# New step orders on all engines of a gated delta rule and mixture-of-experts layer

**Profiler page.** One profiled execution on the slowest core, in us unless ns is written; L12 is line 12 of the kernel. 1 busy time (PEld: TensorE's weight loads), 2 busy tenths in 40 slices (PEclk: granted clock), 3 DMA queues, 4 the chain that ended last, 5 costly groups with the idle time before them and its releaser, 6 DMA issues. The chain is left out here.

```text
span 533.6 us, 22871 instructions; the slowest of 8 cores (516.7 to 533.6 us)
## 1 busy us (share of the span) xinstructions
PE 476.2 (89%) x9388; PEld 333.0 (62%) x9388; DVE 356.2 (67%) x995; ACT 346.7 (65%) x834; POOL 69.2 (13%) x138
## 2 busy tenths in 40 slices
PE   3566899989999998989998999999979988999897
PEld 2223566656666666666666666666656666676686
DVE  2645568868888886865886889787768886233200
ACT  2185567949797877774977797777767883345100
POOL 2020202020303030302030303020203020000000
PEclk9879569979999998986998899798999998789999
DMA  5213030303031211110312031111150000000000
GB/s 115 65 25 92 4 95 8 101 4 100 6 101 27 77 45 60 44 59 6 103 32 79 9 101 45 36 44 33 45 182 8 4 8 4 10 1 5 20 10 11
DMA packets 25706, 24.34 MB, mean 46 GB/s; under 512 B 14979, under 2 KB 20451, under 8 KB 25603
## 3 DMA queue, kind: packets, MB, share of 16 engines
q1 hardware_dynamic: 25603, 22.87, 15.6%
HBM read 21.49 MB, written 0.29 MB: 41 GB/s over the span
## 5 line engine op out<-in xcount | busy, mean ns | idle before, releaser
L1187 DVE TENSOR_TENSOR KB<-KB,tree 128x256 f32<-128x256 f32 (+1 forms) x112 | 48.9, 437 | 18.1 <-PE pair_p L595 10.9
L445 POOL TENSOR_TENSOR f_fix<-f_series,f_pos 128x512 f32<-128x512 f32 x16 | 20.3, 1269 | 305.9 <-DVE f_series L1125 305.9
L1198 DVE TENSOR_TENSOR KQ<-KQ,tree 128x384 f32<-128x384 f32 x96 | 52.0, 542 | 0.0
L455 POOL TENSOR_TENSOR tree<-tree 128x384 f32<-128x384 f32 (+2 forms) x96 | 43.0, 448 | 50.9 <-ACT tree L885 44.7
L966 ACT ACTIVATE X<-solve_p 128x64 f32<-128x64 f32 (+1 forms) x96 | 24.4, 255 | 30.9 <-PE solve_p L648 28.3
L546 PE MATMUL fv_p<-xnT,weights 128*128 128x512 f32 x64 | 41.6, 739 | 1.4 <-DVE f_series L1125 1.4
L648 PE MATMUL solve_p<-T,pairT 32*32 32x16 f32 x2048 | 32.3, 187 | 8.8 <-issue 8.3
L936 ACT ACTIVATE pairT<-pair_p 128x64 f32<-128x64 f32 x64 | 14.6, 228 | 37.3 <-PE pair_p L595 36.6
L1111 DVE SCALAR_TENSOR_TENSOR acc_k<-proj,par,acc_k 128x511 f32<-128x511 f32 (+2 forms) x48 | 35.9, 749 | 3.7 <-ACT acc_k L836 1.0
L595 PE MATMUL pair_p<-KQ,KB 128*32 128x16 f32 (+1 forms) x2048 | 33.4, 200 | 4.5 <-issue 3.8
L648 PEld LDWEIGHTS solve_p<-T,pairT 32*32 32x32 f32 x2048 | 25.1, 114 | 18.9 <-issue 13.2
(11 more groups left out here) (199 smaller groups left out, 1129.5 us busy)
## 6 DMA issues: line engine op xcount, KB each, us to landing
weights<-in_wh SPq DMA_DIRECT2D x16, 512.0 KB, 3.6
betaT<-beta_scratch SPq DMA_DIRECT2D x16, 256.0 KB, 4.0
wo_s<-in_wo SPq DMA_DIRECT2D x4, 512.0 KB, 6.9
gate_w<-in_gate_t SPq DMA_DIRECT2D x4, 440.0 KB, 4.7
up_w<-in_up_t SPq DMA_DIRECT2D x4, 440.0 KB, 5.4
down_w<-in_down_t SPq DMA_DIRECT2D x3, 512.0 KB, 5.1
AqT<-Aq_blocks SPq DMA_DIRECT2D x64, 8.0 KB, 3.2
V_tok<-in_x SPq DMA_DIRECT2D x1, 512.0 KB, 4.2
```

The costliest lines, as they stand in the source:

```text
L455: pool.tensor_tensor(decays(n, l + 1).unsqueeze(2), of[:, :, 0:1], of[:, :, 1:2], ALU.mult).then_inc(s.tree_step, 1)
L1187: dve.tensor_tensor(early, early, of[:, 0:last // (2 * L), 1:2].broadcast_to([P, last // (2 * L), L]), ALU.mult).then_inc(s.decay_step, 1)
L1198: dve.tensor_tensor(late, late, of[:, :, 0:1].broadcast_to([P, (KQT * P - first) // (2 * L), L]), ALU.mult).then_inc(s.decay_step, 1)
```

**Starting point.**

| | us |
|---|---|
| time, median of 3 runs | 537.27 |
| lowest and highest run | 536.09, 540.53 |
| profiled execution: span of its slowest core | 533.6 |
| profiled execution: spans of the eight cores | 516.7 to 533.6 |
| TensorE busy | 476.2 (89%) |
| VectorE busy | 356.2 (67%) |
| ScalarE busy | 346.7 (65%) |

**Reference program.**

```python
x = hidden_states                      # (4, 512, 256)
xn = layernorm(x)
q, k, v = silu(conv4(l2norm(xn @ Wq))), silu(conv4(l2norm(xn @ Wk))), silu(conv4(xn @ Wv))  # 16 heads of 128
beta = sigmoid(xn @ Wb)
g = -exp(A_log) * softplus(xn @ Wfa @ Wfb + dt_bias)
for t in range(512):                   # per sequence and head; S is 128 x 128
    S = S * exp(g[t])[:, None]
    err = v[t] - k[t] @ S
    S = S + beta[t] * outer(k[t], err)
    o[t] = (q[t] * D ** -0.5) @ S
s = (rmsnorm(o) * rms_scale * sigmoid(xn @ Wga @ Wgb)) @ Wo
scores = softmax(xn @ Wr.T)            # the router: 8 experts, the 2 largest kept
w = keep_top2(scores)
f = sum_e w[e] * (silu(xn @ Wg[e].T) * (xn @ Wu[e].T)) @ Wd[e].T + shared_expert(xn)
out = x + s * silu(f)
```

**Patch.** The table of each engine becomes three: an opening and an ending that name each step with its head (`state.0:15`), and a repeating table that is run for 11 slots. The router's block becomes single steps: on TensorE `logits` comes first and `route_turn` after `pairs.0:0`; on ScalarE `route_exp` stands third and `route_copy` far behind; on VectorE the router's steps stay first, next to each other. The number and the shapes of the operations, the buffers and the semaphores are as before. GpSimd (f_sum and the decay tree) and the DMA queue (loads and spreads) have tables in three parts too. The diff, with part of the tables left out:

```diff
--- before.py
+++ after.py
@@ -49,31 +49,129 @@
+PE_OPENING = """
+    logits:0 f_proj:0 q_proj:0 k_proj.0:0 q_sum:0 k_proj.1:0 k_sum:0 v_proj.0:0 v_proj.1:0 gate_proj:0
...
 PE_ORDER = """
-    chunk_gate.0@1 state.0@0 pairs.0@1 q_proj@2 rest.1@0 pairs.1@1 err.1@0 x.1@1 state.1@0 chunk_up.0@1
-    pairs.2@1 update.1@1 q_sum@2 rest.2@0 x.2@1 pairs.3@1 err.2@0 update.2@1 chunk_up.1@1 k_sum@2
-    state.2@0 pairs.4@1 chunk_up.2@1 x.3@1 v_proj.0@2 update.3@1 v_proj.1@2 rest.3@0 chunk_weight.0@1
-    x.4@1 pairs.5@1 chunk_weight.1@1 err.3@0 update.4@1 out.2@0 chunk_weight.2@1 out.3@0 x.5@1 pairs.6@1
-    update.5@1 chunk_gate.1@2 gate_proj@2 out_sum@0 x.6@1 k_proj.0@3 chunk_gate.2@2 update.6@1 turn_kb@1
-    k_proj.1@3 turn_v@2 err.0@1 query_pairs@2 f_proj@3"""
+    v_proj.0@1 rest.3@-1 update.3@0 v_proj.1@1 x.4@0 pairs.5@0 update.4@0 err.3@-1 out.2@-1 out.3@-1 x.5@0
+    pairs.6@0 update.5@0 out_sum@-1 x.6@0 turn_kb@0 k_proj.0@2 update.6@0 k_proj.1@2 gate_proj@1 turn_v@1
+    err.0@0 query_pairs@1 f_proj@2 pairs.0@1 state.0@0 q_proj@2 rest.1@0 pairs.1@1 err.1@0 x.1@1 state.1@0
+    pairs.2@1 update.1@1 q_sum@2 rest.2@0 x.2@1 pairs.3@1 err.2@0 k_sum@2 update.2@1 state.2@0 pairs.4@1 x.3@1"""
+PE_ENDING = """
...
+    pairs.3:15 err.2:14 update.2:15 state.2:14 pairs.4:15 x.3:15 update.3:15 pairs.5:15 rest.3:14 x.4:15
+    err.3:14 chunk_gate.2:16 out.2:14 out.3:14 update.4:15 chunk_gate.0:16 x.5:15 pairs.6:15 update.5:15
+    out_sum:14 chunk_gate.1:16 x.6:15 update.6:15 turn_kb:15 err.0:15 state.0:15 chunk_up.0:16 rest.1:15
+    err.1:15 state.1:15 rest.2:15 err.2:15 chunk_up.1:16 state.2:15 chunk_up.2:16 rest.3:15 out.2:15
+    chunk_weight.0:16 err.3:15 chunk_weight.1:16 out.3:15 chunk_weight.2:16 chunk_gate.1:17 out_sum:15
+    chunk_gate.0:17 chunk_up.1:17 chunk_up.0:17 chunk_gate.2:17 chunk_up.2:17 chunk_weight.1:17
+    chunk_weight.0:17 chunk_weight.2:17 chunk_gate.0:18 chunk_gate.1:18 chunk_up.0:18 chunk_up.1:18
+    chunk_gate.2:18 chunk_up.2:18 chunk_weight.1:18 chunk_weight.0:18 chunk_weight.2:18"""
+ACT_OPENING = """
+    f_abs:0 q_square:0 route_exp:0 q_norm:0 f_exp:0 f_relu:0 k_square:0 f_square:0 f_log:0 f_large:0 k_norm:0
+    tap.0:0 decay:0 tap.1:0 silu_set:0 tap.2:0 silu_q:0 silu_k:0 k_square:1 silu_v:0 f_relu:1 f_abs:1 keep.1:0
...
 ACT_ORDER = """
-    x.6@0 query_top@0 silu_set@1 silu_k@1 solved@0 kb_tok@0 silu_q@1 err.0@0 k_square@2 silu_v@1 ln_set@1
-    f_abs@2 q_square@2 keep.1@1 err.1@0 f_exp@2 x.1@1 f_relu@2 keep.2@1 f_square@2 q_norm@2 x.2@1
-    keep.3@1 f_large@2 err.2@0 f_log@2 tap.0@2 keep.4@1 x.3@1 k_norm@2 decay@2 chunk_silu@1 x.4@1
-    keep.5@1 err.3@0 query_next@1 tap.1@2 out_square@0 x.5@1 tap.2@2 keep_top@1 keep_next@1 out_norm@0"""
+    out_square@-1 x.5@0 query_top@0 keep_top@0 keep_next@0 out_norm@-1 x.6@0 kb_tok@0 silu_set@1 silu_k@1
+    solved@0 silu_q@1 k_square@2 silu_v@1 err.0@0 ln_set@1 f_abs@2 f_relu@2 q_square@2 keep.1@1 err.1@0 f_exp@2
+    x.1@1 f_log@2 keep.2@1 f_square@2 q_norm@2 x.2@1 f_large@2 keep.3@1 tap.0@2 err.2@0 k_norm@2 keep.4@1 x.3@1
+    decay@2 x.4@1 tap.1@2 tap.2@2 err.3@0 query_next@1 keep.5@1"""
...
+DVE_OPENING = """
+    route_shift:0 route_probs:0 route_rank:0 route_rank:1 route_rank:2 route_rank:3 route_rank:4 route_rank:5
+    route_rank:6 route_rank:7 route_pick:0 series:0 f_pick:0 q_norm:0 k_norm:0 conv.0.1:0 conv.0.2:0 conv.0.3:0
+    conv.1.1:0 conv.1.2:0 conv.1.3:0 conv.2.1:0 conv.2.2:0 conv.2.3:0 keys_beta:0 query_diag:0 decay_kb.0:0
...
 DVE_ORDER = """
-    query_diag@1 decay_kb.0@1 start_early@1 state.0@0 start_late@1 keep_queries.0@1 u0@1 rest.1@0
-    flip.0@1 decay_kb.1@1 keep_queries.1@1 decay_kq.1@1 state.1@0 decay_kb.2@1 update.1@1
-    keep_queries.2@1 decay_kq.2@1 rest.2@0 flip.1@1 series@2 decay_kb.3@1 decay_kq.3@1 keep_queries.3@1
-    q_norm@2 update.2@1 f_pick@2 conv.0.1@2 flip.2@1 conv.0.2@2 state.2@0 keep_queries.4@1 decay_kb.4@1
-    decay_kq.4@1 chunk_prod.0@1 update.3@1 conv.0.3@2 flip.3@1 chunk_prod.1@1 rest.3@0 k_norm@2
-    decay_kb.5@1 update.4@1 chunk_prod.2@1 decay_kq.5@1 chunk_hidden.1@1 flip.4@1 chunk_hidden.0@1
-    spread_t@1 conv.1.1@2 conv.1.2@2 spread_late@1 chunk_hidden.2@1 conv.1.3@2 decay_kb.6@1 conv.2.1@2
-    decay_kq.6@1 conv.2.2@2 out_norm@0 conv.2.3@2 keys_beta@2 gate@0"""
+    flip.2@0 keep_queries.4@0 conv.0.1@1 decay_kq.4@0 rest.3@-1 update.3@0 k_norm@1 flip.3@0 decay_kb.5@0
+    conv.0.2@1 decay_kq.5@0 update.4@0 spread_t@0 conv.1.1@1 flip.4@0 conv.1.2@1 decay_kb.6@0 conv.1.3@1
+    conv.2.1@1 spread_late@0 decay_kq.6@0 conv.2.2@1 conv.0.3@1 out_norm@-1 conv.2.3@1 keys_beta@1 query_diag@1
+    decay_kb.0@1 start_early@1 start_late@1 u0@1 gate@-1 state.0@0 keep_queries.0@1 rest.1@0 flip.0@1
+    decay_kb.1@1 keep_queries.1@1 decay_kq.1@1 state.1@0 update.1@1 decay_kb.2@1 decay_kq.2@1 keep_queries.2@1
+    flip.1@1 rest.2@0 series@2 q_norm@2 decay_kb.3@1 keep_queries.3@1 decay_kq.3@1 update.2@1 f_pick@2 state.2@0
+    decay_kb.4@1"""
...
+    flip.3:15 decay_kq.5:15 update.4:15 flip.4:15 spread_t:15 spread_late:15 decay_kb.6:15 decay_kq.6:15
+    out_norm:14 state.0:15 rest.1:15 state.1:15 rest.2:15 state.2:15 chunk_prod.0:16 rest.3:15 chunk_prod.2:16
+    chunk_prod.1:16 chunk_hidden.0:16 chunk_hidden.1:16 gate:14 chunk_hidden.2:16 out_norm:15 chunk_prod.1:17
+    gate:15 chunk_prod.0:17 chunk_prod.2:17 chunk_hidden.1:17 chunk_hidden.0:17 chunk_hidden.2:17
+    chunk_prod.0:18 chunk_prod.1:18 chunk_prod.2:18 chunk_hidden.0:18 chunk_hidden.1:18 chunk_hidden.2:18"""
...
 SP_ORDER = """
-    spread_q@0 spread_u@1 load@4"""
+    spread_q@-1 spread_u@-1 load@2"""
...
 def run(order, slots, steps):
@@ -81,10 +179,16 @@
     order = [entry.split("@") for entry in order.split()]
     for slot in slots:
         for step, ahead in order:
-            n = slot + int(ahead)
             name, *which = step.split(".")
-            if n in (range(H, H + TURNS_LEFT) if name.startswith("chunk") else range(H)):
-                steps[name](n, *map(int, which))
+            steps[name](slot + int(ahead), *map(int, which))
+
+
+def walk(order, steps):
+
+    for entry in order.split():
+        step, n = entry.split(":")
+        name, *which = step.split(".")
+        steps[name](int(n), *map(int, which))
...
-    FIRST = -max(int(entry.split("@")[1]) for entry in (PE_ORDER + ACT_ORDER + DVE_ORDER + POOL_ORDER + SP_ORDER).split())
-    OPENING, HEADS = range(FIRST, FIRST + 2), range(FIRST + 2, H + TURNS_LEFT)
+    SLOTS = range(1, 12)
...
-            run(SP_ORDER, (*OPENING, *HEADS), dict(load=load, spread_q=spread_queries, spread_u=spread_inverse))
+            steps = dict(load=load, spread_q=spread_queries, spread_u=spread_inverse)
+            walk(SP_OPENING, steps)
+            run(SP_ORDER, SLOTS, steps)
+            walk(SP_ENDING, steps)
...
-            def route_logits():
+            def route_logits(n):
...
-            def route_turn():
+            def route_turn(n):
                 pe.wait_ge(s.routed_ready, 1)
...
-            run(PE_ORDER, OPENING, steps)
-            route_logits()
-            route_turn()
-            run(PE_ORDER, HEADS, steps)
+                         chunk_gate=chunk_gate_proj, chunk_up=chunk_up_proj, chunk_weight=chunk_weights, logits=route_logits, route_turn=route_turn)
+            walk(PE_OPENING, steps)
+            run(PE_ORDER, SLOTS, steps)
...
-            def route():
+            def route_exp(n):
                 act.wait_ge(s.shift_ready, 1)
                 act.activation(probs[:, :, :], probs[:, :, :], ACT.Exp).then_inc(s.exp_ready, 1)
+
+            def route_copy(n):
                 act.wait_ge(s.route_turned, 1)
...
-            run(ACT_ORDER, OPENING, steps)
-            route()
-            run(ACT_ORDER, HEADS, steps)
+                                out_norm=out_norm, chunk_silu=chunk_silu, route_exp=route_exp, route_copy=route_copy)
+            walk(ACT_OPENING, steps)
+            run(ACT_ORDER, SLOTS, steps)
...
-            def route():
+            def route_shift(n):
 
                 dve.wait_ge(s.logits_done, 1)
...
+            def route_probs(n):
+
                 dve.wait_ge(s.exp_ready, 1)
                 dve.tensor_reduce(total[:, :], probs[:, :, :], AX.X, ALU.add).then_inc(s.total_ready, 1)
...
+            def route_rank(e):
+
+                if e == 0:
+                    dve.wait_ge(s.probs_ready, 1)
+                mine = probs[:, :, e:e + 1]
+                dve.wait_ge(s.rank_step, 2 * e + 1)
+                last = dve.tensor_tensor(above[:, :, 0:e + 1], mine.broadcast_to([P, NO, e + 1]),
...
+            def route_pick(n):
+
                 dve.wait_ge(s.rank_step, 2 * E + 1)
...
-            run(DVE_ORDER, OPENING, steps)
-            route()
-            run(DVE_ORDER, HEADS, steps)
+                         chunk_prod=chunk_product, chunk_hidden=chunk_weighted,
+                         route_shift=route_shift, route_probs=route_probs, route_rank=route_rank, route_pick=route_pick)
+            walk(DVE_OPENING, steps)
```

(138 more changed lines are left out.)

2 lines of the change are left out of this document (1 added, 1 removed).

**Predicted.** TensorE was taken to bound the kernel from 127 to 420 us, so a new order could only win back its idle time. The terms gave 537.3 - 5 - 0.5 - 2.5 = 529.3 us; predicted 529.5 us, range 520 to 538.

**Effect.** Change in run time: +4.1%.

The changed kernel takes 558.07 us (median of 4 runs, 556.49 to 561.17), the kernel before beside it 538.90 us (4 runs, 536.09 to 544.78): ratio 1.0414, 95% interval 1.0341 to 1.0486. It is slower by 19 us, where 8 us less were forecast. The profiled execution took 556.97 us, with a span of 555.1 us on its slowest core.

The account below looks back on a forecast made before the run.

Parts of the forecast that it names:

- The repeating part: The 11 repeating cycles: mostly the old cycle rotated, TensorE busy for 95% of the stretch, next to nothing expected; -0.5 us.
- The opening: Kernel start: projections follow the logits at once, ScalarE works while VectorE ranks, f_series starts about 4.5 us earlier; -5 us.
- The ending: Last head: expert projections spread between state steps remove the 1.4 us selector wait and about 1.1 us like turn_v's; -2.5 us.
- The way to the other side: Repeating order: conv.0.3 stands shortly before gate_proj needs it; 1 us new VectorE waiting in each of 11 cycles gives 540.3 us.
- The granted clock: Repeating stretch: clock is 0.92 of full speed, and a change of 0.01 there would be worth about 3 us.

**Why the prediction was wrong.**

The kernel was forecast at 529.5 us, 8 us faster than before; it took 558.1 us, 19 us slower (ratio 1.0414). The main cause is the repeating order. With the old order put back on every engine in the 11 repeating slots, and the new opening and ending kept, the kernel took 544.8 us (ratio 1.0135), so that order costs about 2.8%, 15 us. The ending costs about 1.4% (with intervals that overlap a little, but the same 7 to 8 us in the traces), and the opening gives nothing that can be measured.

**The repeating part: -0.5 us forecast, about +15 us measured. This step failed.** It said that the cycle was mostly the old one rotated, that TensorE was busy for 95% of it, and that there was next to nothing to come from it. That bounds what can be won and says nothing of what can be lost. Before, TensorE waited 0.0 us for other engines in heads 1 to 12 (mean of eight cores); of its 16.1 us of idle time there the trace puts 15.4 down to issue, that is to nothing it can name. That is a cycle in which each operand was ready in time, so a swap could hardly gain and could easily break it. After, TensorE waits 11.2 us for other engines and 17.2 us for issue; its idle time grows from 16.1 to 29.3 us, most of the 15.1 us that heads 1 to 12 take longer (2.4 of these fall in head 1, still partly under the opening's table).

One swap is shown. The new VectorE order puts decay_kb.4 (the keys times the decay of solver level 4) right behind f_pick and one short step. f_pick releases GpSimd's f_sum (1.26 us), and decay_kb.4 then takes 1.40 us per head for 0.42 us, with flip.2, a VectorE step that TensorE's update.3 waits for, late behind it. Put into the old kernel by itself, that neighbourhood cost 7 us (544.98 for 537.88 us, ratio 1.0157, 1.0064 to 1.0251); taken out of the new one in part, it took the ratio from 1.0414 (1.0341 to 1.0486) to 1.0263 (1.0158 to 1.0368), which is not clear of noise alone, and again to 1.0261 (1.0179 to 1.0344) with a swap on TensorE besides. How much of the 7 us goes by which wait is not settled: 3.7 us are TensorE's new waits for other engines in heads 1 to 12. The Trainium skill (SBUF — State Buffer, Who interferes with whom) says that a VectorE instruction with two SBUF inputs contends with a GpSimd instruction that reads SBUF, and that one with at most one SBUF input, outside the 2-port modes, does not. The trace agrees: decay_kb has both inputs in SBUF and took 1.45 us beside f_sum, while a convolution step that reads PSUM and one SBUF tile took its usual 0.47 us beside it.

The rest of the repeating part could not be put down to one engine, as one engine's old order does not fit the others' new ones. With VectorE's old order alone the time stayed at 558.3 us, with decay_kb.4 back at 0.42 us; with TensorE's and ScalarE's alone it was 632.7 us; with every engine's 544.8 us. The largest single wait, 0.5 us per head before TensorE's x.6 (the last solver level) for ScalarE's keep_next, gave nothing measurable when the next TensorE step, turn_kb, was put ahead of x.6 to fill it (558.5 us, ratio 1.0352, 1.0255 to 1.0450): that row fell from 5.1 to 1.3 us, and the idle time came back as issue. How the remainder divides among the waits stays open.

**The opening: -5 us forecast, nothing measured.** It said that head 0's work could start some 5 us sooner beside the router, and counted those 5 us at the end. The start itself was seen rightly: the router's waits of 6.2 and 5.4 us are gone, and head 0 is solved at 65.1 us for 71.2. It was wrong to carry it to the end. With the new opening alone and the old order behind it, the medians are 534.4 and 537.7 us and the ratio 0.9998 (0.9943 to 1.0053): up to 3 us may be left of it, not 5. Head 2 was solved at the same 124.0 us in the mean of eight cores, with single cores between 117 and 129 us. In head 1's slot TensorE idled 3.1 us for 0.8, in part for VectorE and ScalarE: it had been sent ahead of engines that had no more slack there. The rest of what was lost up to head 2 was not traced further.

**The ending: -2.5 us forecast, +8 us measured.** It said that spreading the expert projections between the last state steps would remove two waits. They did shrink (1.4 us for the selector to none, 1.1 us of turn_v to 0.6), but the stretch from head 13 on takes 154.0 us for 145.8 (means of eight cores). Its idle time grows by 1.1 us only; the time at half clock grows from 29 to 42 us, and 13 us more at 1.2 GHz instead of 2.4 cost, by an estimate from these two levels, up to half of that, 6.5 us. The new ending costs this whatever stands before it: 152.6 us with decay_kb.4 moved off the GpSimd step, 153.0 with turn_kb moved ahead of x.6, 152.7 with VectorE's old repeating order, against 145.8 with the old ending in the kernel before with the collision put in. No run changed the ending alone, so what in it lowers the clock is not shown.

**The way to the other side** was put at 540.3 us: 1 us of new waiting per cycle, because conv.0.3 stands late and gate_proj needs it. The size per cycle was right and more (TensorE's gaps grow from 1.40 to 2.42 us per head), the place was not: gate_proj had moved back as well and never waited. It is a real hazard all the same: with TensorE's and ScalarE's old orders, and so gate_proj back in its old place, and VectorE's new order kept, TensorE waited 33.0 us for conv.0.3 in 293 us. The chance of 0.10 for slower was far too small for a change that moves nearly every step of four engines.

**The granted clock** was priced at 3 us per 0.01 in the repeating stretch. It fell as well (on the slowest cores 0.92 to 0.88; mean time at half clock in heads 1 to 12, 32 to 41 us), along with the idle time. The Trainium skill (TensorE: Matmul & The Clock Gate, What's actually happening) says that the clock is set by how busy TensorE has recently been; the trace agrees for heads 1 to 12: of the 7.4 falls per core there, 6.9 came soon after TensorE had stood still for more than 0.9 us (before, 4.5 of 4.9). From head 13 on such stops do not account for it: 1.4 of 5.1 falls came after one (before, 1.9 of 3.0).

**What to carry to other kernels.**

Where the bounding engine never waits for another one in the steady part, an order is a fit of all engines together: its idle time bounds the gain, not the loss, and here one engine's order could not be judged, or undone, without the others. Before moving a VectorE step with two SBUF inputs, look at what the step ahead of it releases on GpSimd. Price a start won in the opening by when a head some way into the steady part is done, and not by the first head: here 5.5 us at head 0 had gone by head 2, with the old order behind the new opening.
